# Attention setup: first rows of x loaded ahead of the other transfers, statistics spread over the first slots

## The diff under test

The first quarter of x is loaded in two halves ahead of every other transfer, and the biases and the mask come after the keys and values. Weights and biases have a semaphore each; TensorE awaits the two weights alone. The vector engine computes statistics and scales of the first quarter before it makes the low parts of the weights, scales the bias and prepares the mask. ScalarE takes the root before the high parts of the weights. The other 24 statistics, before in three blocks of eight behind slots -1, 0 and 1, stand as four behind slot -2, eight inside slot -1 (ahead of the key bias), and four behind each of the slots -1, 0 and 1.

```diff
@@ -1056,7 +1056,7 @@
         out_ps = pb("out_ps", [P, 512], F32)
         oT_ps = pb("oT_ps", [P, 512], F32)
 
-        s_x = [sem(f"x_quarter{q}_loaded") for q in range(4)]; s_c = two("kv_loaded"); s_w = sem("weights_loaded")
+        s_x = [sem(f"x_quarter{q}_loaded") for q in range(4)]; s_c = two("kv_loaded"); s_w = sem("weights_loaded"); s_b = sem("biases_and_mask_loaded"); s_half = [sem(f"x_half{k}_loaded") for k in range(2)]
         s_pool = sem("pool_order"); s_dve = sem("dve_order"); s_const = sem("constants")
         s_var = sem("variance"); s_root = sem("root"); s_prep = sem("dve_prepared")
         s_wt = two("weights_transposed"); s_wh = two("weights_hi"); s_wl = two("weights_lo")
@@ -1113,11 +1113,12 @@
 
         @block.sync
         def _(sp):
+            x_tiles = x_sum.rearrange("(t p) d -> p t d", p=P)
+            for k in range(2):
+                half = slice(k * QB // 2, (k + 1) * QB // 2)
+                sp.dma_start(x_all[:, half, :], x_tiles[:, half, :]).then_inc(s_half[k], 16)
             for i, w in enumerate((wq, wo)):
                 sp.dma_start(w_rows[:, i], w.rearrange("(c p) d -> p c d", p=P)).then_inc(s_w, 16)
-            for i, b in enumerate((bq, bk, bv, bo)):
-                sp.dma_start(biases[:, i, :], broadcast_rows(b, P, D)).then_inc(s_w, 16)
-            sp.dma_start(mask_sb[:], mask.rearrange("a b q k -> (a b q) k")).then_inc(s_w, 16)
 
             def load(m):
                 for p in range(2):
@@ -1127,8 +1128,10 @@
                     sp.dma_start(kv_in[p][:], kv_rows[bass.ds((2 * m + p) * P, P), :]).then_inc(s_c[p], 16)
 
             load(0)
-            x_tiles = x_sum.rearrange("(t p) d -> p t d", p=P)
-            for q in range(4):
+            for i, b in enumerate((bq, bk, bv, bo)):
+                sp.dma_start(biases[:, i, :], broadcast_rows(b, P, D)).then_inc(s_b, 16)
+            sp.dma_start(mask_sb[:], mask.rearrange("a b q k -> (a b q) k")).then_inc(s_b, 16)
+            for q in range(1, 4):
                 sp.dma_start(x_all[:, q * QB:(q + 1) * QB, :], x_tiles[:, q * QB:(q + 1) * QB, :]).then_inc(s_x[q], 16)
             sp.dma_start(gate_rows.rearrange("p (c d) -> p c d", d=D), w_gate.rearrange("(c p) d -> p c d", p=P)).then_inc(s_gate, 16)
             with sp.Fori(1, M) as m:
@@ -1145,7 +1148,7 @@
             nc.gpsimd.memset(tiny[:], 1e-09).then_inc(s_const, 1)
             for i in range(4):
                 nc.gpsimd.memset(v32[i][:, :, DK:V1], 1.0).then_inc(s_const, 1)
-            pool.wait_ge(s_w, 16 * 7)
+            pool.wait_ge(s_b, 16 * 5)
 
             def batch(m, p):
                 b = 2 * m + p
@@ -1177,7 +1180,7 @@
         @block.tensor
         def _(pe):
             pe.wait_ge(s_const, 7)
-            pe.wait_ge(s_w, 16 * 7)
+            pe.wait_ge(s_w, 16 * 2)
 
             for i in range(2):
                 for r in range(DC):
@@ -1288,15 +1291,15 @@
         @block.scalar
         def _(act):
             A = nc.scalar
+
+            def root(tiles):
+                A.activation(rstd[:, tiles], var[:, tiles], ACT.Sqrt).then_inc(s_root, 1)
+
+            act.wait_ge(s_var, 1)
+            root(slice(0, QB))
             for i in range(2):
                 act.wait_ge(s_wt[i], 1)
                 A.activation(wT_hi[:, i].rearrange("p c d -> p (c d)"), front[i][:], ACT.Copy, scale=WEIGHT_SCALE).then_inc(s_wh[i], 1)
-
-            def root(tiles):
-                A.activation(rstd[:, tiles], var[:, tiles], ACT.Sqrt).then_inc(s_root, 1)
-
-            act.wait_ge(s_var, 1)
-            root(slice(0, QB))
 
             def between(n):
                 if n == 2:
@@ -1356,20 +1359,12 @@
         def _(dve):
             V = nc.vector
             order = Order(dve, s_dve)
-            dve.wait_ge(s_w, 16 * 7)
-            for i in range(2):
-                dve.wait_ge(s_wh[i], 1)
-                V.scalar_tensor_tensor(wT_lo[:, i].rearrange("p c d -> p (c d)"), front[i][:], WEIGHT_SCALE,
-                                       wT_hi[:, i].rearrange("p c d -> p (c d)"), ALU.mult, ALU.subtract).then_inc(s_wl[i], 1)
-            for p in range(2):
-                dve.wait_ge(s_wl[p], 1)
-            order.tick(V.tensor_scalar(biases[:, 0, :], biases[:, 0, :], 1 / float(DK) ** 0.5, None, ALU.mult))
-            order(V.tensor_scalar(masked[:], mask_sb[:], 0, None, ALU.is_equal))
-            V.nop().then_inc(s_prep, 1)
-
-            def statistics(q):
-                dve.wait_ge(s_x[q], 16)
-                for t in range(q * QB, (q + 1) * QB):
+            def statistics(first, end):
+                for t in range(first, end):
+                    if t >= QB:
+                        dve.wait_ge(s_x[t // QB], 16)
+                    else:
+                        dve.wait_ge(s_half[t // (QB // 2)], 16)
                     order.tick(V.bn_stats(stats[:, t, :], x_all[:, t, :]))
 
             def variances(tiles):
@@ -1388,14 +1383,26 @@
                 order(V.tensor_scalar(w, w, -0.5, 1.5, ALU.mult, ALU.add))
                 order(V.tensor_tensor(r, r, w, ALU.mult))
 
-            statistics(0)
+            statistics(0, QB)
             variances(slice(0, QB))
             scales(slice(0, QB), 1)
+            for i in range(2):
+                dve.wait_ge(s_wh[i], 1)
+                V.scalar_tensor_tensor(wT_lo[:, i].rearrange("p c d -> p (c d)"), front[i][:], WEIGHT_SCALE,
+                                       wT_hi[:, i].rearrange("p c d -> p (c d)"), ALU.mult, ALU.subtract).then_inc(s_wl[i], 1)
+            for p in range(2):
+                dve.wait_ge(s_wl[p], 1)
+            dve.wait_ge(s_b, 16 * 5)
+            order.tick(V.tensor_scalar(biases[:, 0, :], biases[:, 0, :], 1 / float(DK) ** 0.5, None, ALU.mult))
+            order(V.tensor_scalar(masked[:], mask_sb[:], 0, None, ALU.is_equal))
+            V.nop().then_inc(s_prep, 1)
             dve.wait_ge(s_const, 7)
 
             def between(n):
+                if n == -2:
+                    statistics(QB, QB + 4)
                 if -1 <= n <= 1:
-                    statistics(n + 2)
+                    statistics(QB + 12 + 4 * (n + 1), QB + 16 + 4 * (n + 1))
                 if n == 2:
                     variances(slice(QB, B))
                 if n == 3:
@@ -1423,6 +1430,10 @@
 
                 last(dve, s_ql, m, p)
                 V.scalar_tensor_tensor(q32[:], front[0][:, 0:D], 1 / QS, biases[:, 0, :], ALU.mult, ALU.add).then_inc(s_q32[p], 1)
+
+            def early_statistics(m, p, i):
+                if isinstance(m, int) and 2 * m + p == 1:
+                    statistics(QB + 4, QB + 12)
 
             def key_bias(m, p, i):
                 dve.wait_ge(s_c[p], 16 * (m + 1))
@@ -1494,6 +1505,7 @@
                 on(softmax_top, 0, 1)
                 on(finish, -2)
                 on(softmax_shift, 0, 1)
+                on(early_statistics, 2)
                 on(key_bias, 2)
                 on(front_low, 2)
                 on(normalise, 3)
```

More of the change, by code:

```diff
@@ L1290, in _ @@
             A = nc.scalar
-            for i in range(2):
-                act.wait_ge(s_wt[i], 1)
-                A.activation(wT_hi[:, i].rearrange("p c d -> p (c d)"), front[i][:], ACT.Copy, scale=WEIGHT_SCALE).then_inc(s_wh[i], 1)
             def root(tiles):
@@ L1299, in _ @@
             root(slice(0, QB))
+            for i in range(2):
+                act.wait_ge(s_wt[i], 1)
+                A.activation(wT_hi[:, i].rearrange("p c d -> p (c d)"), front[i][:], ACT.Copy, scale=WEIGHT_SCALE).then_inc(s_wh[i], 1)
             def between(n):
```

## What the kernel has to compute

```python
def proj(x, w, b):
    y = x @ w.T + b
    return y.reshape(B, S, H, D_K).transpose(0, 2, 1, 3)
Q = proj(q, wq_w, wq_b); K = proj(k, wk_w, wk_b); V = proj(v, wv_w, wv_b)
scores = jnp.einsum('bhqd,bhkd->bhqk', Q, K) / jnp.sqrt(jnp.float32(D_K))
scores = jnp.where(mask == 0, jnp.float32(1e-09), scores)
attn = jax.nn.softmax(scores, axis=-1)
out = jnp.einsum('bhqk,bhkd->bhqd', attn, V)
out = out.transpose(0, 2, 1, 3).reshape(B, S, H * D_K)
return out @ wo_w.T + wo_b
...
x = x + _L1_xattn_ref(_layernorm(x, axis=-1), ctx_1024, ctx_1024, mask_1x1xSxS2_ik1, ...)
```

## The kernel as it stood

| | |
|---|---|
| Time, median of 3 runs | 1572.52 us (1570.85 to 1574.6) |
| Profiled execution: time / span | 1573.39 us / 1571.7 us |
| PE, DVE, ACT, POOL busy | 82%, 74%, 53%, 30% |
| First transfer of the stage issued | 815.84 us |
| First row normalised | 834.47 us |
| First scores masked | 847.12 us |

### Profiler output for the unedited kernel

One profiled execution on the slowest core, in us unless ns is written; L12 is line 12 of the kernel. 1 busy time (PEld: TensorE's weight loads), 2 busy tenths in 40 slices (PEclk: granted clock), 3 DMA queues, 4 the chain that ended last, 5 costly groups with the idle time before them and its releaser, 6 DMA issues. The chain is left out here.

```text
span 1571.7 us, 31820 instructions
## 1 busy us (share of the span) xinstructions
PE 1283.2 (82%) x10494; PEld 1043.0 (66%) x10495; DVE 1159.7 (74%) x2040; ACT 840.5 (53%) x1282; POOL 472.0 (30%) x491
## 2 busy tenths in 40 slices
PE   6989999999999772999935999999997498750087
PEld 3458888888888631888834888888887254220076
DVE  2869865555656466996527999999996696998844
ACT  4856533333333231663304667676763667877664
POOL 3234755545554303355321223223223000000000
PEclk9999999999999985999975889998986699995599
DMA  9887633323232275673234010000000101337211
GB/s 320 309 260 216 155 52 53 46 49 51 44 54 38 30 235 164 184 215 52 35 65 145 21 28 20 27 27 20 27 15 1 40 1 41 144 124 259 75 52 57
DMA packets 108871, 147.32 MB, mean 94 GB/s; under 512 B 17136, under 2 KB 84720, under 8 KB 106992
## 3 DMA queue, kind: packets, MB, share of 16 engines
q1 hardware_dynamic: 87280, 116.31, 22.5%
q0 software_dynamic: 21504, 29.83, 11.4%
HBM read 92.62 MB, written 53.49 MB: 93 GB/s over the span
## 5 line engine op out<-in xcount | busy, mean ns | idle before, releaser
L734 ACT ACTIVATE top_x_all<-top_h_ps,top_b1T 128x256 f32<-128x256 f32 x448 | 184.5, 474 | 303.9 <-PE top_h_ps L580 296.1
L580 PE MATMUL top_h_ps<-top_xT_hi,top_w_lo 128*128 128x256 f16 x896 | 245.3, 274 | 1.2 <-issue 1.2
L578 PE MATMUL top_h_ps<-top_xT_hi,top_w_hi 128*128 128x256 f16 x896 | 245.4, 274 | 0.9 <-issue 0.9
L579 PE MATMUL top_h_ps<-top_xT_lo,top_w_hi 128*128 128x256 f16 x896 | 245.4, 274 | 0.0
L596 PE MATMUL top_y_ps<-top_w_hi,top_x_all 128*128 x896 | 244.2, 273 | 0.2 <-DVE top_x_all L933 0.2
L598 PE MATMUL top_y_ps<-top_w_hi,top_x_all 128*128 x896 | 244.2, 273 | 0.0
L597 PE MATMUL top_y_ps<-top_w_lo,top_x_all 128*128 x896 | 244.2, 273 | 0.0
L931 DVE CAST top_x_all<-top_x_all 128x512 f16<-128x512 f32 x224 | 98.1, 438 | 150.0 <-ACT top_x_all L734 146.3
L933 DVE TENSOR_TENSOR top_x_all<-top_x_all 128x512 f16<-128x512 f32 x224 | 155.8, 695 | 7.7
L387 POOL DMA_INDIRECT x_sum<-top_x_all,top_row_of_slot x56 | 96.2, 1718 | 178.7 <-DVE top_x_all L945 155.9
L1742 PE MATMUL ffn_ps<-ffn_dT_hi,ffn_yT 128*128 128x256 f16 x192 | 53.8, 280 | 91.1 <-DVE ffn_yT L2022 91.1
(11 more groups left out here) (321 smaller groups left out, 3118.3 us busy)
## 6 DMA issues: line engine op xcount, KB each, us to landing
top_staged<-in_L_xattn_W SPq DMA_DIRECT2D x32, 512.0 KB
top_staged<-in_L_ffn_w SPq DMA_DIRECT2D x32, 512.0 KB
up_raw<-ffn_u_all SPq DMA_DIRECT2D x48, 256.0 KB, 2.1
ffn_yT<-up_raw SPq DMA_DIRECT2D x12, 1024.0 KB, 4.7
kv_rows<-top_w_lo SPq DMA_DIRECT2D x32, 256.0 KB, 4.3
attn_kv_in<-kv_rows SPq DMA_DIRECT2D x32, 256.0 KB, 2.6
top_w_lo<-in_ctx SPq DMA_DIRECT2D x4, 1024.0 KB, 10.3
top_x_all<-in_x SPq DMA_DIRECT2D x4, 1024.0 KB, 12.0
```

Source lines behind the costliest of these rows:

```text
L578: nc.tensor.matmul(out, hi, xT_hi[p][:, c, :], start=(c == 0), stop=False)
L579: nc.tensor.matmul(out, hi, xT_lo[p][:, c, :], start=False, stop=False)
L580: last = nc.tensor.matmul(out, lo, xT_hi[p][:, c, :], start=False, stop=(c == DC - 1))
L734: last = nc.scalar.activation(h32[:, fc * R:(fc + 1) * R], h_ps[:, b, q * R:(q + 1) * R], ACT.Relu, bias=b1T[:, bass.ds(e * FC + fc, 1)], ...
```

## Timing with the edit

Run time stayed within half a per cent, down by 0.45%.

| | before | with the change |
|---|---|---|
| Time, median of 16 runs | 1572.59 us | 1566.11 us |
| Ratio (95% interval) | | 0.9955 (0.9939 to 0.9971) |
| Span of the profiled execution | 1571.7 us | 1565.6 us |
| First transfer of the stage issued | 815.84 | 816.73 |
| First row normalised, after the first transfer | 18.63 us | 12.85 us |

The ratio is 7.1 us of 1572.59 (4.6 to 9.6 us); the medians differ by 6.5 us. The stage starts 0.89 us later in this profile, though nothing ahead of it was changed, so both traces are read from the stage's first transfer on: 834.47 - 815.84 = 18.63 and 829.58 - 816.73 = 12.85.

The account below looks back on a forecast made before the run. The prediction took the 2.56 MB moved before the first row as the setup's limit, and slots as following the vector engine. 4.3 + 3.3 - 0.6 = 7.0 us off 1572.5 gave 1565.5 us, between 1561.5 and 1570.0.

Parts of the forecast that it names:

- the statistics overlap with the preparation of weights and biases: Attention stage setup: with x landing first in 4 to 7 us, statistics, root and scales done by about 827.
- First row 4.3 us earlier: End of the attention stage's setup: first normalised row at 830.2 instead of 834.47.
- the 2.56 MB: Weights, biases, mask, keys, values, first quarter of x: moved before the first row, expected to take 13.7 us as before.
- Later statistics 3.3 us less 0.6 us: First slots: three 2.70 us blocks halved, saving 0.6, 1.35 and 1.35 us; 0.6 us off for x's second quarter possibly late.
- The 7.0 us of the prediction: Whole kernel: total gain forecast, 4.3 + 3.3 - 0.6 us, passed on by the attention stage.
- setup term: Attention stage before the first normalised row: 4.3 us gained by overlapping first-quarter statistics with preparation of weights and biases.
- The way to the other side: TensorE's clock: earlier start puts more slots at low level; four cost 10.2 us, giving 1575.7 us; chance of slower 0.06.

## Afterwards

### Why the prediction was right, and where its terms were off

**The main cause.** The kernel became 7.1 us faster (ratio 0.9955, 0.9939 to 0.9971) because the vector engine now makes the statistics and scales of the first quarter of x, and the low weight parts, while the biases and the mask are still on the way. Before, it did the weights while x was on the way, and the 4.92 us from the first statistic to the first row came behind everything else. The first row came 12.85 us after the stage's first transfer, before 18.63. With the later statistics put back into their three blocks, and the rest of the change kept, the kernel still took 1567.46 us (ratio 0.9971, 0.9959 to 0.9983): the setup is the larger part. The other part is the 24 later statistics, which now stand in smaller blocks and in waits.

**Neither half of the setup gains by itself.** The prediction had the statistics overlap with the preparation of weights and biases; it did not say whether both orders are needed for that. The runs show that they are. With the new order of transfers alone the kernel became slower, 1574.6 us (1.0005 to 1.0025): the one wait for all small loads ended 12.53 instead of 9.51 us after the first issue, and all the work stood behind it. With the new order of work and the spreading, but the old transfers, it took 1570.84 us, no better than the spreading of the later statistics alone with 1570.65 us. In the order of work, TensorE's separate wait for the weights and the statistics ahead of the weight parts were always changed together; what each is worth is not shown.

**First row 4.3 us earlier: the way was right, the size too small.** It came 5.78 us earlier. The prediction let the 2.56 MB that must be there before the first row take as long as before, 13.7 us. They took about 12.3 us: the mask released the vector engine 12.27 us after the first issue, and these 1.44 us are nearly the whole miss of 1.48 us. The rate shows where: before, the queue ran 5.2 us at 92 to 207 GB/s, after, 3.6 us at 81 to 234 GB/s, with 312 to 402 GB/s ahead of that. By these rates the slow stretch moved some 0.83 MB before and 0.50 MB after; the biases and the mask are 0.59 MB, so before, some of the keys, values or x passed slowly with them. Why, no run tells.

**Later statistics 3.3 us less 0.6 us: the sum was right, the terms were not.** The prediction gave 0.6 us for the smaller block ahead of slot 0's masking and 1.35 us each for those of slots 1 and 2, and took off 0.6 us for the second quarter of x, which might come late. From the first row to the masking of slot 2's scores the kernel took 36.74 us instead of 39.31, 2.57 us less, where 2.7 was forecast. With the spreading alone the masking of slot 2 came 2.83 us earlier. Slot by slot:

- Up to slot 0: 0.09 us, where the forecast had 0.6 less 0.6. The second quarter of x did come late, by 0.35 us of waiting. In the two kernels with the spreading and the old order of transfers no such wait stands, and this stretch is 0.51 us shorter than before (12.14 against 12.65).
- From slot 0 to slot 1: 0.90 us instead of 1.35. The vector engine was busy 1.12 us less (10.33 against 11.45), and new waits, 0.17 us for the scores among them, took back 0.22 us.
- From slot 1 to slot 2: 1.58 us instead of 1.35, but not from shorter blocks alone. The vector engine was busy 0.91 us less (11.21 against 12.12) and waited 0.67 us less: the wait for the value products fell from 2.54 to 1.06 us, and a new wait of 0.91 us for scores came in. The prediction had no term for this wait.

**The gain reaches the end.** At slot 2 the lead was 8.35 us (5.52 from the setup, 2.83 from the spreading, each measured by itself), at the last row of the stage 7.6 us, and the timed gain is 7.1 us (4.6 to 9.6). The 7.0 us of the prediction lie inside that interval, and that is in part luck: a setup term 1.5 us too small was made up for by what was not carried from slot 2 to the end, or by the scatter there, which is as large.

**The way to the other side did not come.** The prediction's way to a slower kernel was more slots at a low granted clock of TensorE. From slot 0 to slot 1 the clock did fall, from a mean of 0.67 of full speed to 0.50, the low level throughout, but there the vector engine waited only 0.17 us for scores; from slot 1 to slot 2 it rose instead, from 0.59 to 0.77. From the masking of slot 2 to the last row it was 0.89 before and 0.89 after. Nor is the gain one of the clock: in the timed runs with a mean granted clock of 0.902 over the whole kernel, the kernel took 1564.9 to 1566.1 us with the change (3 runs) and 1569.7 to 1572.6 us before (7 runs).

### What to carry to other kernels

Put the longest chain of work first in the queue and first on the engine, both at once: reordering the transfers alone made this kernel 2.4 us slower, reordering the work alone gained nothing beside the spreading, and together the two orders gave 5.5 us by the masking of slot 2. A wait that takes several loads together costs until the last of them; split it by who needs what, and put last what is needed last. Work that no one awaits yet is best laid into waits that the timeline shows (2.78 us here, filled with 2.71 us of statistics, which left 0.16 us of waiting).

### What the runs showed of the hardware

The four biases (each one row, copied to 128 partitions) and the mask, 576 KB, move slowly: with them last, 81 to 234 GB/s, where x, weights, keys and values ahead of them ran at 312 to 402 GB/s through the same queue. The slow stretch followed them when they were moved in the order. Whether it is the copied row or the size of the pieces was not tried apart.

The same code differs more between executions than the spreading is worth at slot 2 (2.83 us). From the masking of slot 2 to the last row of the stage, where all kernels do the same, it took 341.4 us before, 342.2 with the change, 344.6 with the blocks put back, 338.1 with the spreading alone, 343.8 with the transfers reordered alone and 346.5 with the work reordered and the spreading. TensorE's mean granted clock over that stretch was 0.91 of full speed in the shortest, 0.88 in the longest and 0.89 in the four others.

One profile's span would have put the parts in the wrong order: 1563.9 us with the spreading alone against 1566.3 us with the setup alone, where the medians of the timed runs are 1570.65 and 1567.46 us. Times from the stage's own start, and many timed runs, did not.
